# A first layer with its loads reordered over two queues, and a last layer that prepares its weights in later periods

**Profiler page.** One profiled execution on the slowest core, in us unless ns is written; L12 is line 12 of the kernel. 1 busy time (PEld: TensorE's weight loads), 2 busy tenths in 40 slices (PEclk: granted clock), 3 DMA queues, 4 the chain that ended last, 5 costly groups with the idle time before them and its releaser, 6 DMA issues. The chain is left out here.

```text
span 854.0 us, 15075 instructions
## 1 busy us (share of the span) xinstructions
PE 679.1 (80%) x5000; PEld 522.5 (61%) x5001; DVE 512.9 (60%) x1157; ACT 312.0 (37%) x536; POOL 258.1 (30%) x284
## 2 busy tenths in 40 slices
PE   0114799999899989895098999999874799999995
PEld 0113466666666666653086888888763577777764
DVE  0414666798989688553657555545524677777652
ACT  1111527555574755650222222222102334444431
POOL 2003312242342424301568100005505544444210
PEclk9998569899998999976598999999985899999999
DMA  3890001010004000000295000009401001111000
GB/s 85 273 304 24 25 1 26 1 38 10 27 29 155 13 1 14 14 1 13 78 349 227 25 25 25 25 25 324 112 21 36 25 26 37 37 37 38 26 13 25
DMA packets 50822, 55.27 MB, mean 65 GB/s; under 512 B 19264, under 2 KB 46816, under 8 KB 48992
## 3 DMA queue, kind: packets, MB, share of 16 engines
q1 hardware_dynamic: 43584, 31.70, 12.2%
q0 software_dynamic: 7200, 23.07, 8.0%
HBM read 39.30 MB, written 15.47 MB: 64 GB/s over the span
## 5 line engine op out<-in xcount | busy, mean ns | idle before, releaser
L1496 PE MATMUL eps<-high_w,ehT_high 128*128 x152 | 63.6, 418 | 15.1 <-DVE ehT_low L1436 11.3
L1444 DVE TENSOR_TENSOR act_rows<-act_rows,eps 128x512 f32<-128x512 f32 x38 | 26.1, 688 | 77.0 <-PE eps L1498 58.1
L1498 PE MATMUL eps<-high_w,ehT_low 128*128 x152 | 61.9, 407 | 0.0
L1497 PE MATMUL eps<-low_w,ehT_high 128*128 x152 | 61.7, 406 | 0.0
L803 DVE TENSOR_REDUCE qs<-ps_att 128x4 fp32r<-128x1024 f32 (+1 forms) x48 | 55.4, 1217 | 6.5 <-PE ps_att L1003 6.4
L575 ACT ACTIVATE probs<-ps_att 128x1024 f32<-128x1024 f32 x48 | 47.8, 1019 | 21.6 <-PE ps_att L1025 21.4
L1257 POOL TENSOR_TENSOR low_w<-raw_w,high_w 128x1024 fp32r<-128x1024 f32 x18 | 42.8, 2404 | 30.5 <-DMA raw_w<-in_L_ffn_expert_wv 15.9
L441 POOL TENSOR_TENSOR qk<-rope_a,rope_b 128x512 f32<-128x512 f32 x16 | 20.8, 1298 | 99.9 <-DVE rope_b L793 99.9
L1365 ACT ACTIVATE act_rows<-eps 128x512 f32<-128x512 f32 x38 | 22.8, 599 | 72.2 <-PE eps L1498 72.1
L1496 PEld LDWEIGHTS eps<-high_w,ehT_high 128*128 128x128 f32 x152 | 30.0, 197 | 24.3 <-issue 17.6
L1517 PE MATMUL eps<-high_w,actT_high 128*128 x152 | 39.1, 296 | 3.9 <-issue 2.4
(11 more groups left out here) (323 smaller groups left out, 1917.4 us busy)
## 6 DMA issues: line engine op xcount, KB each, us to landing
slots<-zeros SPq DMA_DIRECT2D x1, 8576.0 KB, 32.4
high_w<-in_L_ffn_expert_wv POOLq DMA_DIRECT2D x6, 1024.0 KB, 8.4
raw_w<-in_L_ffn_expert_wv POOLq DMA_DIRECT2D x6, 1024.0 KB, 12.6
high_w<-in_L_ffn_expert_proj POOLq DMA_DIRECT2D x3, 1024.0 KB, 7.4
raw_w<-in_L_ffn_expert_proj POOLq DMA_DIRECT2D x3, 1024.0 KB, 9.4
rows<-slots SPq DMA_DIRECT2D x19, 128.0 KB, 2.1
slots<-out_rows SPq DMA_DIRECT2D x19, 128.0 KB, 1.7
ctx_in<-in_ctx SPq DMA_DIRECT2D x8, 256.0 KB, 2.7
```

Of the source, the lines that this page charges most:

```text
L1496: nc.tensor.matmul(to, hT_high[lane][:, cc, :], high_w[:, these], start=cc == 0, stop=False)
L1497: nc.tensor.matmul(to, hT_high[lane][:, cc, :], low_w[:, these], start=False, stop=False)
L1498: last = nc.tensor.matmul(to, hT_low[lane][:, cc, :], high_w[:, these], start=False, stop=cc == CC - 1)
```

**Timings so far.**

- time, median of 3 runs: 854.02 us (853.29 to 860.69)
- the profiled execution, its time: 855.81 us
- its span: 854.0 us
- mean granted TensorE clock: 0.914
- busy: TensorE, VectorE, ScalarE, GpSimd: 80%, 60%, 37%, 30%
- DMA, mean over the span: 65 GB/s, 55.27 MB

**Task.**

```python
x = x + tanh(g_xattn[0]) * L0_xattn(layernorm(x), ctx, ctx, wqg, bqg, wkg, bkg, wvg, bvg, wql, bql, wkl, bkl, wvl, bvl, wp, bp)
x = x + tanh(g_ffn[0])   * L0_ffn(layernorm(x), ln1, ln2, conv_w, attn_w, proj_w, router_w, expert_wv, expert_proj)
x = x + tanh(g_xattn[1]) * L1_xattn(layernorm(x), ctx, q_w, k_w, norm_w, gate_w, gate_b)
x = x + tanh(g_ffn[1])   * L1_ffn(layernorm(x), Wg, ln_scale, ln_bias, W1, b1, W2, b2)

# L0_xattn, for the global and the local set of weights (vectors of 256 channels)
scores = einsum("bhdn,bhen->bhde", q * wq + bq, k * wk + bk) * 256 ** -0.5
att = einsum("bhde,bhen->bhdn", softmax(scores), v * wv + bv)
out = 2 * (att_global + att_local) * wp + bp
```

**Change tried.** In the first layer the 22 small loads become a list, of which every second one goes over ScalarE's queue, with the constants and the gates ahead of them; VectorE instead of SyncE raises the semaphores at the start; the scaling of the small weights moves behind the first row statistics. The qkv weights have a semaphore of their own and an earlier place in the queue; ScalarE makes their high part one period earlier and VectorE instead of GpSimd the low part. The zeros are issued after the contexts and keys of the second and third batch. In the last layer the preparation is cut into pieces that stand between the periods. Nothing is computed differently.

```diff
...
-        n_first = n_loads = 0
+        n_loads = 0
+        firsts = [(q_col[:, part, n, :], column(d["L0_xattn_" + kind + v]))
+                  for n, v in enumerate(("g", "l")) for part, kind in enumerate(("wq", "bq"))]
+        firsts += [(tile[r * XD:(r + 1) * XD, n, :, :],
+                    d["L0_xattn_" + kind + v].rearrange("(a r e) -> r a e", r=2, a=PAIRS)[r].partition_broadcast(XD))
+                   for n, v in enumerate(("g", "l")) for r in range(2)
+                   for tile, kind in ((key_w, "wk"), (key_b, "bk"), (value_w, "wv"), (value_b, "bv"))]
+        firsts += [(out_col[:, n, :], column(d["L0_xattn_" + v])) for n, v in enumerate(("wp", "bp"))]
+        n_first = 16 * len(firsts)
...
+        def pipeline(eng, period, first_ready, weights_ready):
 
 
 
             period(0, None, None, None, None)
+            first_ready()
             period(1, 0, None, None, None)
-            between()
+            weights_ready()
             period(2, 1, 0, None, None)
             period(3, 2, 1, 0, None)
             with eng.Fori(0, B - 4) as it:
...
             load_rows(0, 1, rows_in[0])
             load_ctx(0)
             load_keys(0)
-            for n, v in enumerate(("g", "l")):
-                for part, kind in enumerate(("wq", "bq")):
-                    load_first(q_col[:, part, n, :], column(d["L0_xattn_" + kind + v]))
-            for s in every:
-                sp.sem_inc(s, 1)
-            sp.dma_start(g["consts"][:, :], d["consts"]).then_inc(g["consts_in"], 16)
-            for n, name in enumerate(("g_xattn", "g_ffn")):
-                sp.dma_start(g["gate_in"][:, 2 * n:2 * n + 2], d[name].partition_broadcast(P)).then_inc(g["gate_loaded"], 16)
-            for n, v in enumerate(("g", "l")):
-                for r in range(2):
-                    for tile, kind in ((key_w, "wk"), (key_b, "bk"), (value_w, "wv"), (value_b, "bv")):
-                        load_first(tile[r * XD:(r + 1) * XD, n, :, :],
-                                   d["L0_xattn_" + kind + v].rearrange("(a r e) -> r a e", r=2, a=PAIRS)[r].partition_broadcast(XD))
-            for n, v in enumerate(("wp", "bp")):
-                load_first(out_col[:, n, :], column(d["L0_xattn_" + v]))
+            for dst, src in firsts[0::2]:
+                sp.dma_start(dst, src, allow_slow_non_contiguous=True).then_inc(first_loaded, 16)
+            sp.dma_start(qkv_w[:, :, :], d["L0_ffn_attn_w"].rearrange("(c p) n -> p c n", p=P)).then_inc(qkv_in, 16)
             load_rows(1, 2, rows_in[1])
             for n, v in enumerate(("w", "b")):
                 load(ln1[:, n, :], column(d["L0_ffn_ln1_" + v]))
                 load(g["ln2"][:, n, :], column(d["L0_ffn_ln2_" + v]))
             load(conv_w[:, :, :], d["L0_ffn_conv_w"].rearrange("(c p) o k -> p c (o k)", p=P))
-            load(qkv_w[:, :, :], d["L0_ffn_attn_w"].rearrange("(c p) n -> p c n", p=P))
             load(proj_w[:, :, :], d["L0_ffn_proj_w"].rearrange("(c p) n -> p c n", p=P))
             load(router_w[:, :, :], d["L0_ffn_router_w"].rearrange("(c p) n -> p c n", p=P))
             load_rows(2, B, rows_in[2])
 
+            for s in range(2):
+                next_ctx(s)
+
             sp.wait_ge(pads, 1)
             sp.dma_start(d["slots"].rearrange("(b p) n -> p b n", p=P), zeros[:, :].unsqueeze(1).to_broadcast([P, SLOTS // P, C])) \
                 .then_inc(g["slots_zero"], 16)
-            with sp.Fori(0, B - 1) as it:
+            with sp.Fori(2, B - 1) as it:
                 next_ctx(it)
             for part in range(CC + 1):
                 sp.dma_start(*part_load(d, g["first_raw"], FIRST_AT, 0, part)).then_inc(g["first_raw_in"], 16)
...
-            pool.wait_ge(first_loaded, n_first)
...
-            def weights_low():
-                pool.wait_ge(loaded, n_loads)
-                pool.wait_ge(qkv_high, 1)
-                nc.gpsimd.tensor_tensor(qkv_parts[1][:, :, :], qkv_w[:, :, :], qkv_parts[0][:, :, :].bitcast(F32), ALU.subtract) \
-                    .then_inc(qkv_low, 1)
-
-            pipeline(pool, period, weights_low)
+            pipeline(pool, period, lambda: pool.wait_ge(first_loaded, n_first), lambda: None)
...
         @block.scalar
         def _(act):
+            act.dma_start(g["consts"][:, :], d["consts"]).then_inc(g["consts_in"], 16)
+            for n, name in enumerate(("g_xattn", "g_ffn")):
+                act.dma_start(g["gate_in"][:, 2 * n:2 * n + 2], d[name].partition_broadcast(P)).then_inc(g["gate_loaded"], 16)
+            for dst, src in firsts[1::2]:
+                act.dma_start(dst, src, allow_slow_non_contiguous=True).then_inc(first_loaded, 16)
             act.wait_ge(g["gate_loaded"], 32)
...
-                act.wait_ge(loaded, n_loads)
+                act.wait_ge(qkv_in, 16)
                 nc.scalar.copy(qkv_parts[0][:, :, :], qkv_w[:, :, :]).then_inc(qkv_high, 1)
 
-            pipeline(act, period, weights_high)
+            pipeline(act, period, weights_high, lambda: act.wait_ge(loaded, n_loads))
...
-            dve.wait_ge(gates, 1)
-            dve.wait_ge(first_loaded, n_first)
...
-            dve.wait_ge(scaled, 4)
+            for s in every:
+                dve.sem_inc(s, 1)
+
+            def scale_first():
+                dve.wait_ge(gates, 1)
+                dve.wait_ge(first_loaded, n_first)
...
+
+            def weights_low():
+                dve.wait_ge(qkv_high, 1)
+                nc.vector.tensor_tensor(qkv_parts[1][:, :, :], qkv_w[:, :, :], qkv_parts[0][:, :, :].bitcast(F32), ALU.subtract) \
+                    .then_inc(qkv_low, 1)
...
                 work(e, choice)
                 work(r, rotate, 1)
                 work(a, shift_split)
+                if r is None and a is not None:
+                    weights_low()
                 work(e, residual3)
                 work(a, residual1)
...
-            pipeline(dve, period, lambda: dve.wait_ge(loaded, n_loads))
+            pipeline(dve, period, scale_first, lambda: dve.wait_ge(loaded, n_loads))
...
-            pe.wait_ge(prepared, 1)
+            pe.wait_ge(g["consts_in"], 16)
             pe.wait_ge(pads, 1)
...
-            pipeline(pe, period, weights_there)
+            pipeline(pe, period, lambda: pe.wait_ge(prepared, 1), weights_there)
...
-        def pipeline(eng, period, between=lambda: None):
-
-            period(0, None, None, None, None)
-            between()
-            period(1, 0, None, None, None)
-            period(2, 1, 0, None, None)
-            period(3, 2, 1, 0, None)
+        def pipeline(eng, period, *between):
+
+
+            for n in range(4):
+                period(*(n - k if k <= n else None for k in range(5)))
+                if n < len(between) and between[n] is not None:
+                    between[n]()
             with eng.Fori(0, B - 4) as it:
...
-            def weights_low():
+            def product_low():
                 pool.wait_ge(high_made, 1)
-                low_part(product_parts, product[:, :, :])
-                low_part(gateT_parts, gateT[:, :, :])
+                low_part(product_parts, product[:, :, :]).then_inc(low_made, 1)
+
+            def gate_low():
                 pool.wait_ge(high_made, 2)
+                low_part(gateT_parts, gateT[:, :, :]).then_inc(low_made, 1)
+
+            def up_low():
+                pool.wait_ge(high_made, 3)
                 low_part(up_parts, up_w[:, :, :, :].rearrange("p c e h -> p c (e h)")).then_inc(low_made, 1)
...
-            pipeline(pool, period, weights_low)
+            pipeline(pool, period, product_low, gate_low, up_low)
...
             for to in (product, product_parts[0]):
                 for cc in range(CC):
-                    nc.scalar.activation(to[:, cc, :], ps_moe[:, 0, cc * C:(cc + 1) * C], ACT.Identity, scale=w["norm_col"][:, cc:cc + 1])
+                    last = nc.scalar.activation(to[:, cc, :], ps_moe[:, 0, cc * C:(cc + 1) * C], ACT.Identity,
+                                                scale=w["norm_col"][:, cc:cc + 1])
+            last.then_inc(high_made, 1)
+            act.wait_ge(turned, 2)
             nc.scalar.copy(gateT[:, :, :], halved(ps_moe[:, 1, :])).then_inc(ready, 1)
             nc.scalar.copy(gateT_parts[0][:, :, :], halved(ps_moe[:, 1, :])).then_inc(high_made, 1)
-            act.wait_ge(turned, 2)
+            act.wait_ge(turned, 3)
             nc.scalar.copy(lnT[:, :, :, :], ps_moe[:, 2, 0:2 * CC * E1].rearrange("p (t c e) -> p t c e", t=2, c=CC))
-            nc.scalar.copy(pick[:, :], g["consts"][0:E1, PICK:PICK + G * P])
             nc.scalar.copy(chooseT[:, :, :], ps_moe[:, 2, 2 * CC * E1:3 * CC * E1].rearrange("p (c e) -> p c e", c=CC)).then_inc(ready, 1)
 
-            act.wait_ge(ready, 3)
-            nc.scalar.copy(up_parts[0][:, :, :], up_w[:, :, :, :].rearrange("p c e h -> p c (e h)")).then_inc(high_made, 1)
+            def up_high():
+                nc.scalar.copy(pick[:, :], g["consts"][0:E1, PICK:PICK + G * P]).then_inc(ready, 1)
```

(106 more changed lines are left out.)

**After the run.** The kernel now needs 4.8% less time.

The changed kernel takes 815.61 us in the median (809.79 to 819.84, 4 runs), the kernel before 854.11 us (853.29 to 860.69, 4 runs) beside it: a ratio of 0.952, 95% interval 0.947 to 0.957. The medians differ by 38.5 us; the interval of the ratio stands for 37 to 45 us. The profiled execution took 812.09 us, its span is 810.3 us, and the mean granted TensorE clock 0.926 (0.914 before). Busy shares are 83% for TensorE, 63% for VectorE, 38% for ScalarE and 32% for GpSimd.

What follows compares the result with a forecast made beforehand. Two stretches without steady work, at the start of the first and last layers, set the gain; the pipelines between keep their instructions. 854.0 - 36 - 4.5 = 813.5, say 814 us; range 806 to 823 us.

Steps and rivals of the forecast that it cites:

- 36 us at the start of the first layer: First layer: channel sums of batch 0 start 17.5 us earlier, the second sums near 36 us instead of 72.00; 36 us gained together.
- the second term: Start of the last layer: first turn of u about 6 us earlier, 1.5 us given back, 4.5 us gained net.
- the 20 us from the first sums to the second: First layer: with the second context there first and weights split beforehand, the distance is the bare chain, about 20 us.
- the statistics done early: First layer: row statistics already done behind the rows when the small loads land near 13 us; no gain of its own.
- fear that the zeros would hold up the filled pipeline: First layer, fourth context: the zeros stall the filled pipeline for it as VectorE stood idle before, 22.8 us.
- strongest way to slower: Small loads no sooner (17.5 us lost), zeros stall 22.8 us, last layer 10 us net of its gain: 864 us; slower 0.02.
- The first step: Last layer: the sum using the gather starts near 643.5 us instead of 648.88, first turn of u about 6 us earlier.
- the 1.5 us for what is given back: Last layer: moved preparation falls partly into idle time of the next two periods, giving back 1.5 us.

**Why the prediction was right, and where a term was off.**

The forecast was 814 us (806 to 823), from 36 us at the start of the first layer and 4.5 us at the start of the last; measured were 815.61 us, 38.5 us less than before. The sum is right; the second term was too large by about 2 us, which is less than the scatter of the times (10 us over four runs), so that the total comes so close is in part luck.

**The main cause: the fill of the first layer's pipeline no longer waits for transfers and weight preparation.** The channel sums of batch 1, the first work of VectorE in period 2, start at 36.49 us instead of 72.00: 35.5 us of the 38.5. They were forecast near 36 us; of this, the 20 us from the first sums to the second had no row behind it, and 20.47 were measured. Four parts make them up, each measured by taking it out or doing it alone:

- *Issue over two queues and increments off SyncE, 11.3 us together.* With the small loads, constants and semaphore increments back on SyncE the first channel sums went from 16.02 to 27.32 us. One issue takes 0.6 us; 22 small loads with the increments, whose gap in the issues is 4.5 us, filled SyncE's queue until 22.7 us in the old kernel. The Trainium skill, page "DMA: Bandwidth & Descriptors", section "Issuing engines are not separate DMA queues", says that starting DMAs from several engines saves only the sequencer's issue time, usually small beside the transfer. The trace agrees that issue time is saved; for loads of 1 to 32 KB it was not small, as eleven issues fewer on SyncE are about 7 us.
- *Order on VectorE, 6.2 us.* In that same run the sums started at 27.32 us where the old kernel had 33.55, though the last small load landed within 0.2 us of the old time: statistics, normalisation and scores of batch 0 had run before it. The forecast had the statistics done early, but did not give this its own price.
- *Zeros behind the contexts, 12.0 us.* Moved alone in the old kernel, the distance from the first to the second channel sums fell from 38.45 to 26.43 us. Put back in the new kernel, they cost 16.5 us at the second sums (some 13 us by the times), as the second context waits for 8.6 MB and the zeros' issue, now just ahead of the first sums, has 5.3 us less to hide behind.
- *Early split of the qkv weights, 6.0 us.* Put back between the periods it made the distance 26.44 us instead of 20.47. ScalarE's 1.46 us and GpSimd's 3.42 us then stand between batch 0's normalisation and TensorE's next period. In the new kernel VectorE makes the low part in 1.74 us while TensorE works, and nothing waits for it.

The forecast's fear that the zeros would hold up the filled pipeline did not come true: they moved at a DMA share of 0.98 between the second and third channel sums, and that stretch took 27.80 us, 28.29 before. (For its strongest way to slower the forecast gave 864 us, which adds 10 us in the last layer to the sum that has the gain in it; net of that gain, as it was worded, it would be 868.)

**The term that was mis-sized: the last layer, forecast at 4.5 us net.** From its first matmul to the end the last layer took 216.5 us before and 214.3 after in the two first traces, 2.2 us; over four traces with each form the medians are 216.65 and 214.05 us, 2.6 us, with ranges that overlap (216.5 to 221.6 and 213.4 to 218.3). The first step was right: the turn of u came 6.6 us earlier (11.23 us after the first matmul instead of 17.83; about 6 forecast). Wrong was the 1.5 us for what is given back; until the first logits, the first product of the memory attention, it was 3.9 us (27.42 against 24.70 us after the first matmul leave 2.7 of the 6.6). Of these, 2.2 us were lost on GpSimd, whose low part of u waits behind a gather's issue and the gate's low part, 1.1 us between the turn of the memory and the logits, where TensorE makes the 16 bias matmuls (1.84 us busy), and 0.5 us in the query and gate matmuls (4.73 us before, 5.25 after: they ran at half clock to the end, 0.41 us each, where the last six before took 0.28 to 0.29). The forecast counted on idle time for the moved pieces, and GpSimd had some: it stood idle for 2.27 us before 604.97 us, with the gate's high part ready at 602.32, but the gate's low part, 1.29 us, has its place a period later, right ahead of the low part of u. An earlier place for it was not tried. With the old last layer in the new kernel the time was 0.9539 of the old kernel's against 0.952, which does not tell the two apart. The stretch to the first logits does (27.4 to 27.7 us in the four old traces, 24.4 to 24.7 in the four new); the length of the whole layer does so only in the median.

**What neither the forecast nor one pair of traces could tell: the clock.** The two first traces differ by 43.7 us in span, 5 us more than the medians. Of that, 4.4 us lie between the third and fourth channel sums, where the granted clock was 0.72 before and 0.89 after, as a mean of stretches at full and at half clock (2.4 and 1.2 GHz). At the third sums it was at half in both; with TensorE busy nearly all the while, it rose about 1.5 us later in the new kernel and about 12 us later in the first trace of the old. A second execution of the old kernel had 0.89 and 37.24 us there, just as the new one, and the new kernel with its loads back on one queue had 0.79 and 39.42 us. So this part cannot be laid to the change; what sets the clock in a given execution was not settled. Nor was the reason why the zeros moved alone took 17.8 us off the median, where the sums came only 11.9 us sooner.

**What to carry to other kernels.**

Ahead of a pipeline, list what the first steady period needs, and order every queue by it: a bulk transfer that is needed late goes behind the last small load that is needed early, and loads of a few KB are counted by their issues. Look behind each wait of a chain for the next one, and price each on its own: moving the zeros alone gave 12 us of the 18, because the weight split stood right behind them and kept its 6. Work moved out of a prologue goes to an engine whose next instruction is not the one that the chain waits for, and a difference of a few us between two traces is laid to a change only when a second trace of the same kernel lacks it.

**What the runs showed of the hardware that was not expected.**

- A queue holds the issuer, not only the transfer. Behind the 8.6 MB the issue of a 256 KB context took 22.74 us in the kernel before and 24.04 us with the zeros put back, where the same instruction takes 0.4 us on a free queue. So SyncE itself stood still, and all that its program had behind it.
- Raising the semaphores is not free on VectorE: the row statistics, whose rows had landed by 3.56 us in the run with the increments on SyncE, started at 7.50 us in the changed kernel. It cost nothing here, as the scaling waits until 13.63 us.
- The sum over 128x512 elements that uses the gathered rows took 2.23 us beside GpSimd's low part of the expert weights, 1.16 us beside the shorter low part of the product, and 0.75 us in the median of its eight executions. The Trainium skill, page "SBUF — State Buffer", section "Who interferes with whom", says that a VectorE instruction with two inputs in SBUF contends with a GpSimd instruction that reads SBUF, as the two share a port pair. These three lengths agree with it.
